# Straight programs in place of loops in the attention and the shared feed-forward, and two jobs of the attention one step later

## The diff under test

Both helpers that ran a loop, `each_chunk` of the shared part and `each_batch` of the attention, now write out every chunk and every batch; the engines of the shared part that had no loop go through the same helper. In `SLOTS` the second token transpose goes from step 0 to step 1 and the last context quad of the batch before from step 1 to step 2. The order in the list, and with it the bank of each job, stays.

```diff
@@ -665,7 +665,6 @@
 
         J, KD, D, KI, CH, E, NTL = s.J, s.KD, s.D, s.KI, s.CH, s.E, s.NTL
         PART = 16
-        ALONE = 6
         GT = 8
         GROUPS = s.NTL // GT
         OTHERS = [c for c in range(s.NCH) if not first <= c < first + count]
@@ -764,13 +763,7 @@
 
         def each_chunk(eng, body):
 
-            for c in range(ALONE):
-                body(c, c % 2, c // 2)
-            pairs = count // 2 - 1
-            with eng.Fori(ALONE // 2, pairs) as i:
-                for u in range(2):
-                    body(2 * i + u, u, i)
-            for c in range(2 * pairs, count):
+            for c in range(count):
                 body(c, c % 2, c // 2)
 
         def is_last(c):
@@ -942,11 +935,7 @@
                     act.activation(score[:], tokens.top_logit[:], ACT.Sigmoid).then_inc(score_ok, 1)
                     act.wait_ge(score_ok, 1)
                 hi_of(0, 0)
-                if scatter:
-                    for c in range(count):
-                        slices(c, c % 2, c // 2)
-                else:
-                    each_chunk(act, slices)
+                each_chunk(act, slices)
 
             @block.vector
             def _(dve):
@@ -1085,12 +1074,9 @@
                     first_places()
                     places(0)
                 lo_of(0, 0)
+                each_chunk(dve, slices)
                 if scatter:
-                    each_chunk(dve, slices)
                     dve.wait_ge(tables_ok, 4)
-                else:
-                    for c in range(count):
-                        slices(c, c % 2, c // 2)
                 for j in range(J):
                     add(count - 1, j, (count - 1) % 2, (count - 1) // 2)
 
@@ -1701,7 +1687,7 @@
         dve_passed = sem("dve_passed")
 
 
-        SLOTS = [(0, "a", "m", 1, 0), (0, "b", "x", 0, 1), (0, "b", "x", 1, 1), (1, "b", "c", 3, -1),
+        SLOTS = [(0, "a", "m", 1, 0), (0, "b", "x", 0, 1), (1, "b", "x", 1, 1), (2, "b", "c", 3, -1),
                  (2, "b", "p", 0, 1), (3, "b", "p", 1, 1),
                  (4, "a", "m", 2, 0), (4, "b", "t", 0, -1), (4, "b", "t", 1, -1), (5, "b", "c", 0, 0),
                  (6, "b", "o", 0, -1), (7, "b", "o", 1, -1),
@@ -1728,12 +1714,7 @@
 
         def each_batch(eng, body):
 
-            body(0, 0)
-            body(1, 1)
-            with eng.Fori(1, B // 2 - 2) as i:
-                for v in range(2):
-                    body(2 * i + v, v)
-            for b in range(B - 4, B):
+            for b in range(B):
                 body(b, b % 2)
 
         with nc.Block() as block:
```

## The program it belongs to

```python
x = L0_attn_x                                   # (32, 512, 256)
x = x + 0.5 * ffn(layernorm(x))
x = x + window_attention(layernorm(x))
x = x + 0.5 * ffn(layernorm(x))

def window_attention(x):                        # 16 heads of 16 channels
    q, k, v = split(einsum('btd,ed->bte', x, w_in) + b_in, 3)
    scores = einsum('bhqd,bhkd->bhqk', q, k) * scale
    scores = where(abs(i - j) <= 128, scores, -1e30)
    ctx = einsum('bhqk,bhkd->bhqd', softmax(scores), v)
    return x + einsum('btd,ed->bte', ctx, w_out) + b_out

def ffn(x):                                     # 32 experts, inner width 512
    shared = (silu(x @ gw) * (x @ uw)) @ dw
    ids, score = argmax(x @ gate_w), sigmoid(max(x @ gate_w))
    routed = grouped_mm(silu(g) * u)            # g, u: the token times score, by the weights of its expert
    return shared + routed
```

## Where the time went without the edit

| | before |
|---|---|
| median of 3 runs | 4834.38 us |
| profiled execution, its own time | 4834.61 us |
| its span | 4833.1 us |
| TensorE matmul busy (PE) | 4453.8 us, 92% |
| TensorE weight load busy (PEld) | 3585.5 us, 74% |
| VectorE busy (DVE) | 2787.8 us, 58% |
| ScalarE busy (ACT) | 2085.3 us, 43% |
| GpSimd busy (POOL) | 2297.0 us, 48% |

### Its profile

How to read it: one execution, slowest core, us unless ns; L and a number is a source line. 1 busy time by engine, 2 the same in 40 slices (tenths; PEclk the granted TensorE clock), 3 DMA queues, 4 the chain that set the end, 5 groups by cost and what they waited for, 6 DMA issues and landing times. The chain is left out here.

```text
span 4833.1 us, 101155 instructions
## 1 busy us (share of the span) xinstructions
PE 4453.8 (92%) x28094; PEld 3585.5 (74%) x28095; DVE 2787.8 (58%) x8521; ACT 2085.3 (43%) x4288; POOL 2297.0 (48%) x2451
## 2 busy tenths in 40 slices
PE   7889997999995999999999999997889799999998
PEld 6778886888884666666666666665778688888777
DVE  7864442333335777777777777876865333333355
ACT  3345432333332555555555555553335333333332
POOL 3444305455553555545554455543436535544355
PEclk9999999999997999999999999998989899999999
DMA  7766523343333545445554455543547533433277
GB/s 231 258 208 221 166 74 124 117 132 118 131 104 104 148 144 148 144 145 146 148 149 136 145 145 146 153 120 127 166 144 249 177 110 120 137 124 118 73 242 229
DMA packets 531016, 727.79 MB, mean 151 GB/s; under 512 B 43600, under 2 KB 390224, under 8 KB 530768
## 3 DMA queue, kind: packets, MB, share of 16 engines
q1 hardware_dynamic: 478544, 557.25, 37.7%
q0 software_dynamic: 52224, 167.82, 10.4%
HBM read 430.77 MB, written 292.03 MB: 150 GB/s over the span
## 5 line engine op out<-in xcount | busy, mean ns | idle before, releaser
L2043 DVE CUSTOM_DVE_ANT_0 at_masked<-at_psS,at_beyond 128x256 f32<-128x256 f32 (+1 forms) x2048 | 911.6, 484 | 345.1 <-PE at_psS L2164 301.2
L1924 ACT ACTIVATE at_probT<-at_psT 128x384 f32<-128x384 f32 x1024 | 455.2, 490 | 277.3 <-PE at_psT L2182 275.1
L1921 ACT ACTIVATE at_probT<-at_psT 128x512 f32<-128x512 f32 x512 | 305.9, 598 | 463.3 <-PE at_psT L2179 463.3
L2164 PE MATMUL at_psS<-at_k_st,at_q_st 96*128 96x256 f32 (+1 forms) x2048 | 487.3, 320 | 8.8 <-DMA at_q_st<-stack_d 5.3
L1851 POOL TENSOR_SCALAR_AFFINE_SELECT at_probT<-at_probT 128x512 f32<-128x512 f32 x384 | 246.3, 642 | 486.8 <-ACT at_probT L1924 386.9
L2164 PEld LDWEIGHTS at_psS<-at_k_st,at_q_st 96*128 96x128 f32 x2048 | 394.5, 197 | 47.1 <-DVE at_nmax L2043 14.2
L2182 PE MATMUL at_psT<-at_q_st,at_k_st 98*128 98x384 f32 x1024 | 394.0, 386 | 8.1 <-ACT at_probT L1924 7.3
L2194 PE MATMUL at_psC<-at_probT,at_v_col 128*32 128x256 f32 (+1 forms) x4096 | 389.8, 453 | 5.0 <-POOL at_probT L1855 1.4
L1855 POOL TENSOR_SCALAR_AFFINE_SELECT at_probT<-at_probT 128x512 f32<-128x512 f32 x384 | 244.4, 636 | 246.7 <-ACT at_probT L1921 246.7
L2182 PEld LDWEIGHTS at_psT<-at_q_st,at_k_st 98*128 98x128 f32 x1024 | 206.4, 202 | 83.5 <-ACT at_probT L1924 74.1
L2179 PE MATMUL at_psT<-at_q_st,at_k_st 98*128 98x512 f32 x512 | 247.7, 485 | 20.0 <-DMA at_q_st<-at_mT_lo 19.2
(11 more groups left out here) (424 smaller groups left out, 13838.2 us busy)
## 6 DMA issues: line engine op xcount, KB each, us to landing
stack_d<-at_pr_hi SPq DMA_DIRECT2D x128, 512.0 KB, 2.8
at_k_st<-stack_d SPq DMA_DIRECT2D x128, 384.0 KB, 4.2
at_q_st<-stack_d SPq DMA_DIRECT2D x256, 192.0 KB, 4.7
stack_d<-at_pr_lo SPq DMA_DIRECT2D x128, 256.0 KB, 3.1
grouped_d<-zeros SPq DMA_DIRECT2D x20, 1024.0 KB, 7.2
f2e_x<-grouped_d SPq DMA_DIRECT2D x148, 128.0 KB, 2.0
routed_d<-f2e_o SPq DMA_DIRECT2D x148, 128.0 KB, 1.7
f1e_x<-grouped_d SPq DMA_DIRECT2D x144, 128.0 KB, 2.0
```

The costliest lines, as they stand in the source:

```text
L1921: act.activation(probT[t][:, 2 * i:2 * i + 2, 0:2 * P], bank[:].rearrange("p (h q) -> p h q", h=2), ACT.Exp).then_inc(ex_ok, 1)
L1924: act.activation(probT[t][:, i, :], bank[:, 0:3 * P], ACT.Exp).then_inc(ex_ok, 1)
L2043: last = dve.tensor_tensor_reduce(masked[(S_AT[t] + i) % S_BANKS][:, n * 2 * P:n * 2 * P + w].rearrange("p (a c) -> p a c", c=P), psS[(S_A ...
L2164: last = pe.matmul(psS[(S_AT[t] + i) % S_BANKS][:, n * 2 * P:n * 2 * P + w], q_st[g][0:ROWS, head, t * P:(t + 1) * P], k_st[g][0:ROWS, hea ...
```

## Forecast, written ahead of the run

The prediction took TensorE, nearly all matmul time, to bound the attention. From 4834 us it took 59 for loop turns, 7 for slots and 6 for shared parts: 4762 us, range 4735 to 4797.

## Timing with the edit

Change in run time: -1.5%.

The kernel after takes 4760.32 us (median of 4 runs, 4755.73 to 4769.80) against 4832.58 us of the kernel before, measured beside it: 0.9854 of it, 95% interval 0.9836 to 0.9872. Timed again later, beside other runs of the kernel before (4824.74 us), it took 4765.32 us, 0.9877 (0.9860 to 0.9893).

The account below looks back on a forecast made before the run.

Parts of the forecast that it names:

- Where the cost stood: Attention loop turns: VectorE waits 12 times about 3.1 us, then TensorE 13 times for mT_lo, 39.7 us together, on the path.
- the rest on the clock: Attention loop turns: what the waits leave of the 4.5 us a turn is the lower clock, 0.97 against 1.00.
- loop term: Attention batch loop: writing it out saves 4.5 us at each of thirteen turns (batches 2 to 27), 59 us.
- The slots: Attention: slots standing a step later remove two bank waits, counted as 7 us.
- two small bank waits: Attention: transpose behind the maxima in its bank, little outside loop turns; context quad behind the first transpose, 8.3 us of TensorE.
- I expect no new wait: Projection behind the moved slots: it still has a step of over 3 us, so no wait should appear.
- The shared parts: Three shared parts: few loop turns, little TensorE waiting, 12.1 us on VectorE in the last; 6 us gained for all three.
- The way to the slower side: Straight program brought in by DMA: stalls of 4 us in each of 26 batches, giving 4866 us; chance of slower 0.03.
- the main term: The attention's loop turns: 59 us saved by writing out the loop, the largest part of the forecast gain.

## Looking back

### Why the time came out where it was forecast, and which terms were off

The main cause is VectorE's loop over batches. With nothing changed but VectorE's batches written out, the kernel took 4772.26 us instead of 4827.61, 55.4 us less, where the whole change gave 72.3 us in its first timing and 59.4 in its second; with VectorE's loop alone put back into the changed kernel, 4797.66 us instead of the 4760 to 4765 us of the changed kernel. The loops of the other four engines cost nothing that shows at their turns once VectorE's is gone: from behind their entry to their last turn, 1818 to 2908 us, each 109 us held 132 to 136 score uses at clock 1.00, the rate of straight batches. Only at the entry and the end were stretches slower (124, 128 and 129 uses).

- Where the cost stood: the prediction put TensorE's wait of 3.05 us for mT_lo (the low part of the turned maxima, which VectorE writes), and behind it VectorE's stop of about 3.1 us, on the path at each turn, and the rest on the clock. This held as a mechanism. The count was coarse: TensorE's 13 waits were twelve of 3.10 to 3.68 us and one of 0.2. The trace of a turn shows VectorE standing for 3.27 us, TensorE for 3.41 us, and then 5 us at granted clock 0.50, its 1.2 GHz level. The Trainium skill (TensorE: Matmul & The Clock Gate, "What's actually happening") states that the throttled clock is the default and that activity releases it; the trace agrees, 1.00 before the stop, 0.50 after it, 0.99 in the next 5 us.
- The size of the loop term: 59 us were forecast, from 128 uses in 109 us inside the loop against 133 outside it. The working has a slip: 109 x 128/133 is 104.9, not 104.5, which makes 4.1 us a turn, 53 us for thirteen, and a sum of 4768 us. All attention programs straight with the old slots gave 52.1 us by time (62.0 in the attention of its profile), VectorE's alone 55.4, so either figure is near. The split was less so: the forecast had 39.7 us of waits and some 19 of clock. With the attention straight and the old slots, TensorE's time without matmuls fell by 33.1 us (122.3 to 89.2) and its matmul time by 28.9 (1629.0 to 1600.1). The 39.7 us of waits went, but others grew behind them, that for the transfer of the maxima beside the queries from 14.8 to 24.6 us (1600 to 3200 us).
- The slots: 7 us were forecast, as two small bank waits, added to the loop term. That they add to it failed. With the loops kept, the moved slots alone took 28.0 us off, since TensorE could work on while VectorE stood, waited 1.25 us a turn for the score banks instead, and kept its clock behind six of the twelve waits; moved slots and straight programs so hide in part the same cost. The size behind straight programs isn't settled. The attention is 10.3 and 13.3 us shorter in the two profiles with the moved slots than in the one without, and runs of one kernel differ by as much (4755.73 to 4769.80 us). TensorE's time without matmuls is 6.6 and 6.9 us less, near the 7 of the forecast. The waits net 7.6 us at the matmuls (12.7 for xT_lo, the turned tokens, and 0.2 for mT_lo go, 5.3 for ctxt, the quad's division, come) and 14.0 us at the weight loads (20.6 and 8.4 go, 15.0 come); which of the two is what they cost, no run shows.
- "I expect no new wait" was wrong: the projection behind the moved context quad waits for its division, those 5.3 us at the matmul and 15.0 us at the weight load, and the wait for the transfer beside the queries grew by some 10 us with the straight programs.
- Each slot as a gain by itself: it isn't so. With the context quad moved and the second transpose left at step 0, the straight kernel took 4793.28 us, 28.0 us more than the changed one. Step 1 then has no job, and TensorE waits 16.8 us (29 times) for exponentials one step later; that the empty step is the reason is argued from the order of the rows. The transpose moves into the step that the quad leaves, and the quad's move without the transpose's is a loss. The transpose's move without the quad's wasn't run.
- The shared parts: 6 us were forecast, none came. Their three spans were 879.2 us before and 881.0 us after, and the last part's wait of 12.1 us stayed, at 11.9. So it was no wait of the loop turns.
- The way to the slower side, stalls for a long program that has to be brought in: the instruction queues did move more, 85 and 163 packets before (2.73 MB), 168 and 158 after (4.04 MB), but the straight batches ran at clock 1.00 with 132 to 138 score uses in 109 us, and VectorE has no stop left. The Trainium skill (Runtime: NRT & Kernel Launch, "Instruction fetch mechanics") says that the next instructions are fetched ahead in sequence, and that a taken branch whose target isn't at hand forces a fetch before execution goes on. The first half agrees with the straight kernels here. The second agrees with VectorE's turn, 2 instruction packets and no other DMA in 3.6 us around the stop; that the fetch is what VectorE stood for is argued from this, and no run isolated it. For TensorE, whose loop turns too, no stop of this size shows, and why VectorE alone pays at each turn stays open.

So the mechanism of the main term was right, and that the sum met the time within 2 us (4762 forecast, 4760.32 measured, 4765.32 when timed again) is in part luck: the loop term was 6 us larger than its own working gives, the shared parts gave none of their 6 us, and the slots' 7 us were added to a term that they overlap with.

### What to carry to other kernels

Where a trace holds the same work inside a loop and outside it, compare equal stretches of the two: the difference prices the loop turn, clock included. Look for the one engine whose stop at the turn is on the path, and for the job that stands behind that engine; either the loop of that engine alone goes, or the job moves, and the two gains overlap. When a job is moved between the steps of a pipeline, ask also what fills the step it leaves. And don't count a wait that goes as a gain in full: here 39.7 us of waits went, and 33.1 us of idle time with them, as other waits grew behind them.

### What the runs showed of the hardware

- A loop turn of VectorE stopped it for 2.94 to 3.53 us with all engines looping (twelve turns in each of two kernels), and for 1.91 to 2.23 us with the other engines straight (twelve turns). TensorE's own turn, of over a thousand matmuls and loads, showed no such stop: with VectorE alone straight, no wait of its matmuls from 1830 to 2900 us was longer than 0.8 us.
- A stop of TensorE of 3.41 us was followed by 5 us at granted clock 0.50. Of twelve waits of 1.17 to 1.48 us at the turns of the kernel with the moved slots alone, six left the clock at 1.00, and behind the other six it fell, in one to 0.60 over 4 us.
